# x stored without gaps between its rows; the pad kept on the first eight adjacency tiles only

## The edit

The host no longer appends 320 floats to each row of a part of x, so each part is one stretch of memory without gaps, and the five parts follow each other without gaps. The loads write the same bytes to the same places of SBUF in the same order. The tensor in_x shrinks by 5 x 128 x 1280 bytes. The pad of the first eight adjacency tiles stays.

```diff
 def two_layer_gnn(nc, x, first_adj, adj, rows, out):
     D = rows.shape[1] // 3
-    TJ = ((x.shape[0] // P - PAD * len(X_PARTS)) // D - 2) // BLOCKS
+    TJ = (x.shape[0] // (P * D) - 2) // BLOCKS
...
                 if q == 0:
                     n, first = 2 + n, 0
-                at, row = (first * D + q * PAD) * P, n * D + PAD
+                at, row = first * D * P, n * D
                 sp.dma_start(head[:, first:first + n, :].rearrange("p t d -> p (t d)"),
-                             x[at:at + row * P].rearrange("(p f) -> p f", p=P)[:, 0:n * D]
+                             x[at:at + row * P].rearrange("(p f) -> p f", p=P)
                              ).then_inc(x_loaded[q], 16)
...
-        parts = [np.pad(part.reshape(P, -1), ((0, 0), (0, PAD))).reshape(-1) for part in parts]
+        parts = [part.reshape(-1) for part in parts]
         in_maps.append({"in_x": np.concatenate(parts), "in_first_adj": np.pad(steps[:PADDED], ((0, 0), (0, 0), (0, PAD))),
                         "in_adj": np.ascontiguousarray(steps[PADDED:]), **shared})
```

## What the kernel has to compute

```python
h = jnp.maximum(_layernorm(x, axis=-1), 0.0)
a = (adj == 1).astype(x.dtype)                      # layer 0
deg = jnp.sum(a, axis=1, keepdims=True)
x = x + (jnp.einsum('ij,jf->if', a, h) / deg) @ W0.T + b
h = jnp.maximum(_layernorm(x, axis=-1), 0.0)
wh = h @ W1                                         # layer 1
e = wh @ a1 + (wh @ a2).T
e = jnp.where(e > 0, e, 0.2 * e)
e = jnp.where(adj > 0, e, -9e15)
x = x + jax.nn.elu(jax.nn.softmax(e, axis=-1) @ wh)
```

## The kernel as it stood

| | |
|---|---|
| time, median of 3 runs | 832.52 us (832.34 to 832.6) |
| profiled execution: its own time | 829.15 us |
| profiled execution: span of the slowest core (of all cores) | 827.4 us (821.0 to 827.4) |
| moved by DMA | 273.86 MB, mean 331 GB/s |
| busy: TensorE matmul / VectorE / ScalarE | 79% / 69% / 25% |

### Profiler output for the unedited kernel

How to read it: one execution, slowest core, us unless ns; L and a number is a source line. 1 busy time by engine, 2 the same in 40 slices (tenths; PEclk the granted TensorE clock), 3 DMA queues, 4 the chain that set the end, 5 groups by cost and what they waited for, 6 DMA issues and landing times. The chain is left out here.

```text
span 827.4 us, 14176 instructions; the slowest of 8 cores (821.0 to 827.4 us)
## 1 busy us (share of the span) xinstructions
PE 655.1 (79%) x5440; PEld 546.7 (66%) x5440; DVE 569.7 (69%) x1368; ACT 209.4 (25%) x455; POOL 25.8 (3%) x31
## 2 busy tenths in 40 slices
PE   4998657666669888987978978877887878978896
PEld 3886545445459676776867767666675757766785
DVE  6875638577676767677586776757656577767666
ACT  4783118668430201001020010201101020112222
POOL 0001000000000000000000000000000001100000
PEclk9999999999999999899999999999999999999999
DMA  8999999999999999999999999999999999999993
GB/s 269 343 341 341 333 341 342 339 341 336 343 337 330 339 343 339 339 336 331 346 339 337 338 332 338 335 338 339 334 340 339 341 337 340 339 340 335 340 338 115
DMA packets 38495, 273.86 MB, mean 331 GB/s; under 512 B 4273, under 2 KB 4658, under 8 KB 5554
## 3 DMA queue, kind: packets, MB, share of 16 engines
q1 hardware_dynamic: 38450, 273.30, 97.6%
HBM read 272.76 MB, written 0.52 MB: 330 GB/s over the span
## 5 line engine op out<-in xcount | busy, mean ns | idle before, releaser
L1020 PE MATMUL agg_ps<-h,eq 128*128 128x258 f16 x4032 | 505.9, 280 | 148.1 <-PEq L351 125.1
L1020 PEld LDWEIGHTS agg_ps<-h,eq 128*128 128x128 f16 x4032 | 392.3, 100 | 248.4 <-issue 158.6
L740 DVE TENSOR_SCALAR eq<-adj_in 128x2048 f16<-128x2048 int32 (+1 forms) x260 | 315.1, 1213 | 211.9 <-DMA adj_in<-in_adj 208.2
L1063 PE MATMUL strip_ps<-y,prob 128*128 (+1 forms) x1024 | 126.9, 277 | 2.1 <-PEq L351 1.6
L1063 PEld LDWEIGHTS strip_ps<-y,prob 128*128 128x128 f32 x1024 | 119.3, 192 | 5.4 <-issue 2.0
L478 ACT ACTIVATE agg_raw<-agg_ps 128x258 f32<-128x258 f32 x63 | 23.7, 386 | 361.9 <-PE agg_ps L1020 360.4
L870 DVE SCALAR_TENSOR_TENSOR prob<-r_row,g_col,mask 128x1024 f32<-128x1024 f32 (+3 forms) x67 | 82.7, 1237 | 3.1 <-ACT g_col L549 0.8
L467 ACT ACTIVATE gt<-adj_in,cst 128x2048 uint8<-128x2048 int32 x32 | 63.2, 1997 | 45.8 <-DMA adj_in<-in_adj 45.7
L423 POOL TENSOR_TENSOR head<-head,a_and_b 128x512 f32<-128x512 f32 x16 | 20.2, 1262 | 679.8 <-DVE head L769 619.8
L769 DVE SCALAR_TENSOR_TENSOR head<-agg_raw,scale_deg,head 128x128 f32<-128x128 f32 x126 | 36.8, 348 | 1.5
L496 ACT ACTIVATE log_var<-mean_var,cst 128x4 f32<-128x4 f32 (+2 forms) x21 | 6.2, 296 | 120.4 <-DVE mean_var L778 120.4
(11 more groups left out here) (120 smaller groups left out, 227.2 us busy)
## 6 DMA issues: line engine op xcount, KB each, us to landing
adj_in<-in_adj SPq DMA_DIRECT2D x246, 1024.0 KB, 9.4
adj_in<-in_first_adj SPq DMA_DIRECT2D x8, 1024.0 KB, 21.0
head<-in_x SPq DMA_DIRECT2D x3, 1024.0 KB, 18.4
adj_in<-in_adj SPq DMA_DIRECT2D x3, 512.0 KB, 8.5
head<-in_x SPq DMA_DIRECT2D x1, 640.0 KB, 5.4
head<-in_x SPq DMA_DIRECT2D x1, 512.0 KB, 7.5
adj_in<-in_adj SPq DMA_DIRECT2D x2, 256.0 KB, 8.6
out_rows<-adj_in SPq DMA_DIRECT2D x2, 192.0 KB, 1.9
```

The costliest lines, as they stand in the source:

```text
L740: nc.vector.tensor_scalar(eq[:, g % EQ_RING, part], adj_in[:, g % ADJ_RING, part], 1.0, None, ALU.is_equal).then_inc(eq_made if g < CHUNKS ...
L1020: mm = nc.tensor.matmul(agg_ps[:, bank, 0:HW], rows, h[:, j, 0:HW], start=first, stop=last)
L1063: mm = nc.tensor.matmul(strip_out(i), prob[:, n % PROB_RING, i * P:(i + 1) * P], y[:, rows, :], start=(n == 0 and i % PER_BANK == 0), stop ...
```

## On the chip

About level: a run takes 0.45% more time than it did.

| | before | changed |
|---|---|---|
| time, median of 6 runs each, side by side | 832.43 us (830.89 to 832.93) | 836.98 us (834.67 to 838.78) |
| ratio, 95% interval | | 1.0045 (1.0032 to 1.0059) |
| profiled execution, its own time | 829.15 us | 838.78 us |
| its span, slowest core (all cores) | 827.4 us (821.0 to 827.4) | 837.0 us (829.5 to 837.0) |

What the traces show as a difference is about twice the usual one.

The account below looks back on a forecast made before the run. The prediction took the DMA stream to bound the kernel and added 0.1 us for the rate of the x parts to 832.5 us, giving 832.6 us, between 830.0 and 835.2.

Parts of the forecast that it names:

- the stream bounds the kernel: Whole run: DMA engines busy from about 4 us, long middle at 338 GB/s; TensorE and VectorE wait for tiles.
- the layout of x's rows: Loads of x, 4.3 MB or some 13 us of stream: 341 against 338 GB/s, 1% or 0.1 us.
- the only term is the rate at which the x parts come in: Loads of x: bytes, instruction count and packet lengths stay, so only their rate can change, worth 0.1 us.
- the way to the other side: Loads of x: gapless rows share memory banks, 13 us become 15.6, time 835.1 us; slower by over 0.2%: chance 0.23.

## Afterwards

### Why the prediction missed

The forecast was no measurable change, 832.6 us with a range of 830.0 to 835.2; measured were 836.98 us beside 832.43 us, ratio 1.0045 (1.0032 to 1.0059). The kernel came out slower, beyond the range.

**The main cause.** Taking the gaps out made in_x 819,200 bytes shorter, and with that the large adjacency tensor in_adj, 248 of the 256 tiles, came to stand elsewhere in memory, where it is read about 1% more slowly: from 100 to 800 us the eight cores moved 335.5 GB/s on average where they had moved 338.9, at a DMA share of 1.00 before and 0.99 to 1.00 after. With 819,200 unread bytes put between the first eight tiles and in_adj, and every load of x left as changed, the kernel took 829.79 us beside 830.17 us for the kernel before, ratio 0.9999 (0.9988 to 1.0010). With the same bytes behind the last input it kept the loss, 842.75 us beside 840.76 us, ratio 1.0032 (1.0007 to 1.0057); with them behind in_x, in that same series, it took 840.32 us, ratio 0.9999 (0.9975 to 1.0023). That in_adj's place decides is shown through lengths: the addresses themselves are not in the trace.

**Right: the stream bounds the kernel.** The prediction took the kernel to be bound by its DMA stream. The DMA share stays at 0.99 to 1.00 from 100 to 800 us, and the loss is one of the stream's rate. That VectorE started the third part of x 0.6 us earlier, on the mean of the cores, gained nothing.

**Right: the layout of x's rows is worth nothing by itself.** The prediction took from the trace of before that the stream runs alike while rows with and without gaps come in (341 and 338 GB/s) and gave the layout 0.1 us. With the rows of x contiguous and the gaps moved behind each part, so that all lengths stayed, the kernel took 829.84 us beside 829.99 us, ratio 0.9998 (0.9989 to 1.0006). The Trainium skill, page "DMA: Bandwidth & Descriptors", section "Latency and other measured facts", has a table row on DMA copies between tensors in HBM that are slow when the rows lie a large power of two apart, from 512 KiB to 8 MiB, and advises a pad of a few KiB or tiles laid out contiguously. The rows of x are 4 to 8 KiB apart, far below those pitches, and a pad of 1280 bytes on them changed nothing, as that ratio shows.

**Wrong: "the only term is the rate at which the x parts come in".** This is the step that failed. The prediction named the bytes, the packets and the row layout as what the change could touch, and left out that a shorter tensor moves every tensor declared after it. x itself was loaded slightly sooner in the profile (its three 1 MB parts landed 17.6 us after their issue, on the mean of the cores' medians, 18.1 us before). The term left out is the rate of the other 260 MB, which the prediction put at no change without a reason: they came in 1% more slowly in the profiled executions, some 7 us, and the medians lie 4.6 us apart.

**Wrong, too: the way to the other side.** It was that "the x parts come a fifth slower", 835.1 us. Slower was the outcome, but not by that way; the time lay 1.9 us beyond it because the loss is spread over most of the run and not over the 13 us of x.

**Also fallen: a state set at the start.** A tempting story for a loss spread over the run is that gaps in the first loads set the 16 engines apart and that this lasts. With x contiguous and the old lengths the kernel starts without x's gaps and does not lose (0.9998). Taking the tiles' gaps out of the changed kernel as well added nothing (1.0046 beside 1.0045), though that edit also moved in_adj.

**Open.** Why one place is read more slowly than another was not found. The mean time of an 8192-byte packet rose from 384.3 to 388.1 ns with the median at 309 ns in both, and 95% of the packets took less than 735 ns before and 764 ns after, so it is the slow packets that became slower or more. What holds them up is not shown. The Trainium skill, page "HBM Reference", section "Specifications (TRN2)", says that the two cores of a domain share its bandwidth; that the 1% comes from one core's stream against its neighbour's was not tried.

Nor is the distance to in_adj, the summed length of what is declared ahead of it, the whole rule. A kernel with gaps in x and tile gaps of 480 bytes has the changed kernel's distance and a ratio of 1.0020 (0.9999 to 1.0040), which settles nothing. One with the changed distance and gaps on nearly all tiles has 1.0013 (1.0003 to 1.0022), a smaller loss than the changed kernel's, so the spacing of the tiles inside in_adj counts too.

The lengths suggest a pattern that no run set out to test. The two distances with a loss near 0.45%, 14,024,704 and 12,713,984 bytes (1.0045 and 1.0046), are whole multiples of 128 KiB; the two others, 14,843,904 and 13,533,184 bytes (1 and 1.0014), are odd multiples of 32 KiB. The tiles of in_adj are 1 MiB apart in all four, so within a kernel all tiles start alike in this respect; with gaps on nearly all tiles they are 1,212,416 bytes apart, an odd multiple of 32 KiB, and do not. Four distances are too few to call it a rule.

### What to carry to other kernels

When a kernel lives on one long stream from memory, list among the effects of a change the lengths of the tensors declared ahead of the one that is streamed: a change of 0.8 MB in a 4 MB tensor cost 0.45% through a 260 MB tensor that it never touched. To test a layout fairly, keep all lengths, with unread bytes if need be; then the rows of x with and without gaps were equal to within about 0.1%. Before crediting a pad with how its rows are read, put the same bytes behind the tensor and time that.

### What the runs showed that was not expected

819,200 unread bytes, read by no instruction, decided over 4 us: behind in_x or behind in_first_adj the ratio was 0.9999, behind the last input 1.0032. The loss showed in no new wait, only in longer waits for tiles (216.8 against 208.2 us of VectorE's time) and in packets 1% longer (388.1 against 384.3 ns) at nearly the same DMA share, and at 12 us the slower kernel was ahead by 0.6 us on the mean of its cores. The kernel before itself took 832.4, 830.0, 840.8 and 830.2 us in four series, the last three on three different chips, up to 1.3% apart, so a difference of 0.45% can be read only beside runs of the same series.
